# Splitting the experts' weights under the first attention, fetching them in its last steps, and folding the second attention's heads inside the experts

## The chip, the core and the metric

The kernel runs on one core of a Trainium2 chip. The metric is the device time of one execution in microseconds, the median of three runs. The engines are TensorE (PE, matmuls and transposes; PEld is its loading of weights), VectorE (DVE), ScalarE (ACT), GpSimd (POOL) and SyncE (SP), which here does little but issue DMAs.

## The reference, cut to what matters

There are 128 sequences of 128 rows of 256 numbers. Four stages follow one another, each with a residual:

```python
x = x + L0_xattn(layernorm(x), ctx)      # cross attention, 16 heads of 16
x = x + L0_ffn(layernorm(x))             # 8 experts, two per sequence: gelu(h @ W1[e] + b1[e]) @ W2[e] + b2[e]
x = x + L1_xattn(ctx, ctx, layernorm(x), mask)   # Wq, Wk, Wv of 16x16 for every head, then Wo
x = x + L1_ffn(layernorm(x))             # spiking network

# in L0_ffn: W1 is (8, 256, 1024), W2 is (8, 1024, 256)
top_vals, top_idx = jax.lax.top_k(gate_logits, 2)
for i in range(2):
    e = top_idx[..., i].reshape(-1)[:batch]      # so the experts of all sequences come from the first sequence's rows
    h = gelu(einsum('bsd,bdh->bsh', x, W1[e]) + b1[e][:, None, :])
    out = out + gate_scores[..., i:i+1] * (einsum('bsh,bhd->bsd', h, W2[e]) + b2[e][:, None, :])
```

## The kernel before

Products keep the precision of f32 by splitting each operand into a high and a low half of f16, and multiplying three times (`three_passes`). So each weight has to be split once: ScalarE makes the high half (f32 times a power of two, rounded to f16), and the low half is the scaled number minus the high half.

**Phase 1, the first attention** (`attention(..., first=True)`), handles two sequences as a unit, 64 units. Each engine runs a hand-written list of tasks once a step; a task with lag L handles in step s the unit s-L, so that units overlap and no engine is asked to wait long. `DEPTH` is 12: after the last unit has begun, 12 steps follow in which less and less is left. All DMAs of this phase are issued by SP, in the order of its list, and all go into one queue (q1 of the profile). Three tasks of SP's list matter here: `stack_q` and `stack_k` (six DMAs each, which bring queries and keys back from a scratch in the layout of the scores), and `place_max` (two small DMAs, which bring the row maxima back from `max_scratch` into the rows of `qS`). TensorE's `score_t(0)` of a unit waits for `place_max` (`d_mp`). `t_max` (L933) is TensorE's transpose of the same maxima, once a step; its start times are used below as the steps' clock.

Inside this phase the class `SplitAhead` already splits the first eight blocks of W1 (one row block of each expert): every fifth unit SP loads a block of 512 KB into `region` (task `ahead`, last in SP's list, L1264), ScalarE makes the high half (L1268), and VectorE the low half (L1272), both kept in the buffers `w1_first`. Four more loads are made for the blocks after them.

**Between phases 1 and 2** stands a block of its own (`prepare_experts` and `prepare_shared_heads`, run `together`). It splits the 24 other blocks (W1's second half and all of W2), multiplies the first unit's gate, finds its experts and lists them, turns the bias b1, and folds the second attention's small matrices: Wq with Wk, Wv with Wo, and the mask in several layouts.

**Phase 2, the experts** (`experts`), is again a list of steps over 64 units. **Phase 3** is the second attention with the spiking network behind it.

## Time and profile before

| | us |
|---|---|
| three runs | 3810.5, 3816.41, 3818.51; median 3816.41 |
| the profiled execution | 3812.08, its span 3810.3 |
| TensorE busy in the span | 3604.0 (95%) |
| VectorE, ScalarE, GpSimd busy | 3069.8 (81%), 2230.2 (59%), 2267.4 (60%) |
| mean share of the 16 DMA engines on q1 | 51.4% |
| mean granted TensorE clock | 0.979 of full speed |

A busy share is an average over stages with different limits; what a change is worth has to be read in the stage that it touches, by what ends the waits there. Times in rows are microseconds from the start of the span.

### The profile page before, as it was taken

Reading aid. Unit: us, or ns where it says so; the run is one execution under the profiler, and the core shown is the slowest. Engines: PE = TensorE matmul, PEld = TensorE weight load, DVE = VectorE, ACT = ScalarE, POOL = GpSimd, SP = SyncE. Lnnn points to the kernel's source line nnn. Section 1 sums busy time; section 2 is a strip of 40 time slices with the busy share of each in tenths; the row PEclk is TensorE's granted clock in tenths of the full one; section 3 lists DMA queues with packets and bytes.
Section 4 is the critical chain, followed back from the end, with each engine's and each line's share of the span. In section 5 each row is a group of like instructions: output and inputs, shape, how many; then the busy total and the mean of one; then the engine's idle time right before and its main releaser. Section 6 shows DMA issues by size and latency. Waiting matters only on the chain. (4 is left out here: it accounts for less than half of the span.)

```text
span 3810.3 us, 135766 instructions
## 1 busy us (share of the span) xinstructions
PE 3604.0 (95%) x47920; PEld 2830.6 (74%) x47920; DVE 3069.8 (81%) x5334; ACT 2230.2 (59%) x4591; POOL 2267.4 (60%) x3317
## 2 busy tenths in 40 slices
PE   6999999995799999999999998799999989999999
PEld 4777777773588888888888886466666668888888
DVE  5899998995777877777787777699999867777777
ACT  3777777775444444444444444487888765555554
POOL 5677766764244443333333333477777778888887
PEclk9999999997899999999999999799999999999999
DMA  4777777774434433344443333688889942222222
GB/s 133 202 209 210 212 213 213 206 213 144 123 102 111 104 92 100 85 106 96 102 100 86 103 88 85 160 226 226 225 228 226 219 138 78 77 76 76 76 76 72
DMA packets 852354, 534.91 MB, mean 140 GB/s; under 512 B 264467, under 2 KB 826836, under 8 KB 851588
## 3 DMA queue, kind: packets, MB, share of 16 engines
q1 hardware_dynamic: 850660, 525.48, 51.4%
q8 instruction: 422, 6.91, 0.8%
q14 instruction: 216, 1.77, 0.2%
q0 software_dynamic: 1056, 0.75, 0.1%
HBM read 267.26 MB, written 230.95 MB: 131 GB/s over the span
## 5 line engine op out<-in xcount | busy, mean ns | idle before, releaser
L1630 ACT ACTIVATE phase_spare<-phase_loop_hid,phase_b1T 128x128 f32<-128x128 f32 x2048 | 584.6, 368 | 712.2 <-PE phase_loop_hid L197 695.4
L1176 DVE TENSOR_REDUCE phase_loop_mx<-phase_loop_score 128x8 f32<-128x1024 f32 x512 | 623.2, 1217 | 88.2 <-PE phase_loop_score L908 85.7
L1596 PE MATMUL phase_loop_moe_y<-phase_w,phase_spare 128*128 x2048 | 693.6, 379 | 0.2
L1070 ACT ACTIVATE phase_loop_pt<-phase_loop_scoreT 128x1024 f32<-128x1024 f32 x448 | 459.0, 1024 | 175.7 <-PE phase_loop_scoreT L948 175.0
L1598 PE MATMUL phase_loop_moe_y<-phase_w,phase_spare 128*128 x2048 | 558.2, 273 | 0.0
L195 PE MATMUL phase_loop_hid<-phase_loop_moe_h,all_w_first_hi 128*128 128x128 f16 x2048 | 448.9, 219 | 0.0
L196 PE MATMUL phase_loop_hid<-phase_loop_moe_h,all_w_first_hi 128*128 128x128 f16 x2048 | 448.8, 219 | 0.0
L196 PE MATMUL phase_loop_hid<-phase_loop_moe_h,phase_w_hi 128*128 128x128 f16 x2048 | 448.8, 219 | 0.0
L197 PE MATMUL phase_loop_hid<-phase_loop_moe_h,all_w_first_lo 128*128 128x128 f16 x2048 | 448.8, 219 | 0.0
L197 PE MATMUL phase_loop_hid<-phase_loop_moe_h,phase_w_lo 128*128 128x128 f16 x2048 | 448.8, 219 | 0.0
L195 PE MATMUL phase_loop_hid<-phase_loop_moe_h,phase_w_hi 128*128 128x128 f16 x2048 | 448.7, 219 | 0.0
L1648 DVE TENSOR_SCALAR phase_spare<-phase_spare 128x512 f16<-128x512 f32 x512 | 256.4, 501 | 233.1 <-PE phase_loop_moe_y L1598 177.9
L1993 POOL TENSOR_TENSOR phase_loop_pt<-phase_loop_pt 128x512 f32<-128x512 f32 x256 | 364.0, 1422 | 113.6 <-ACT phase_loop_pt L1963 113.5
L1651 DVE SCALAR_TENSOR_TENSOR phase_spare<-phase_spare 128x512 f16<-128x512 f32 x512 | 413.5, 808 | 17.6
L1596 PEld LDWEIGHTS phase_loop_moe_y<-phase_w,phase_spare 128*128 128x128 f16 x2048 | 200.2, 98 | 186.9 <-issue 1.1
L977 PE MATMUL phase_loop_av<-phase_loop_pt,phase_loop_vx 128*32 128x128 f32 x8192 | 318.4, 279 | 21.5 <-POOL phase_loop_pt L620 10.8
L2016 DVE SCALAR_TENSOR_TENSOR phase_loop_sp_cnt<-phase_loop_sp_y,phase_loop_sp_cnt 128x512 f32<-128x512 f32 x256 | 320.2, 1251 | 8.8
L977 PEld LDWEIGHTS phase_loop_av<-phase_loop_pt,phase_loop_vx 128*32 128x32 f32 x8192 | 197.9, 109 | 94.1 <-issue 42.9
L1514 POOL TENSOR_TENSOR phase_loop_moe_gd<-phase_loop_moe_g 128x2 f32<-128x2 f32 x64 | 12.6, 196 | 425.2 <-DVE phase_loop_moe_g L1676 425.2
L195 PEld LDWEIGHTS phase_loop_hid<-phase_loop_moe_h,all_w_first_hi 128*128 x2048 | 200.4, 98 | 53.0
L1598 PEld LDWEIGHTS phase_loop_moe_y<-phase_w,phase_spare 128*128 128x128 f16 x2048 | 200.4, 98 | 17.5
L196 PEld LDWEIGHTS phase_loop_hid<-phase_loop_moe_h,all_w_first_hi 128*128 x2048 | 200.5, 98 | 5.1
(296 smaller groups left out, 11108.5 us busy)
## 6 DMA issues: line engine op xcount, KB each, us to landing
qk_scratch<-phase_loop_qk SPq DMA_DIRECT2D x192, 256.0 KB, 3.0
phase_loop_cin<-in_ctx SPq DMA_DIRECT2D x128, 256.0 KB, 4.3
x_scratch<-phase_loop_x SPq DMA_DIRECT2D x128, 256.0 KB, 3.1
h_scratch<-phase_loop_hr SPq DMA_DIRECT2D x128, 256.0 KB, 3.3
phase_loop_qS<-qk_scratch SPq DMA_DIRECT2D x384, 64.0 KB, 2.7
phase_loop_kS<-qk_scratch SPq DMA_DIRECT2D x384, 64.0 KB, 2.4
ks_scratch<-ct_scratch SPq DMA_DIRECT2D x384, 64.0 KB, 2.3
all_w_first_lo<-ks_scratch SPq DMA_DIRECT2D x128, 192.0 KB, 4.5
```

Source lines behind the costliest of these rows:

```text
L195: eng.matmul(out, l_hi, r_hi, start=start, stop=False)
L196: eng.matmul(out, l_hi, r_lo, start=False, stop=False)
L197: return eng.matmul(out, l_lo, r_hi, start=False, stop=stop)
L977: m = pe.matmul(av_bank[32 * j:32 * j + 32, ch * S:(ch + 1) * S], vx[u.slot4][:, a, 2 * b + hh, :], pt[n % len(pt)][:, hh * CH + j, :], st ...
L1070: act.activation(pt[n % len(pt)][:, :, :], score_t_bank[:, :].rearrange("p (j n) -> p j n", j=HB2), ACT.Exp, scale=exp_scale).then_inc(s_e ...
L1176: v.tensor_reduce(to, score_bank[:, :].rearrange("p (h j n) -> p h j n", h=2, j=CH), AX.X, ALU.max).then_inc(s_mx.sem, 1)
L1596: pe.matmul(o[:, :], hh[n % NH][:, j, :], row, start=half == 0 and j == 0, stop=False, skip_group_check=True)
L1598: m = pe.matmul(o[:, 0:D], hl[n % NH][:, j, :], row[:, 0:D], start=False, stop=half == 1 and j == 3, skip_group_check=True)
L1630: i = act.activation(hf[n % NF][:, j, :], hid(u, n)[:, j * S:(j + 1) * S], ACT.Gelu, bias=w["b1"][:, bass.ds(e * HB + (4 * half + j), 1)], ...
L1651: v.scalar_tensor_tensor(out=hl[n % NH][:, :, :], in0=hf[n % NF][:, :, :], scalar=p2(H_X), in1=hh[n % NH][:, :, :], op0=ALU.mult, op1=ALU. ...
L1993: g.tensor_tensor(q[n][:, :, :], r[n][:, :, :], r[n][:, :, :], ALU.mult).then_inc(s_q.sem, 1)
L2016: v.scalar_tensor_tensor(out=cnt[n % 2][:, :, :], in0=yy, scalar=at_least[n], in1=cnt[(n - 1) % 2][:, :, :], op0=ALU.is_ge, op1=ALU.add).t ...
```

## The change

The first attention splits all 32 blocks, one in every second unit. SP loads block n at the end of a step and, at the same place, stores block n-2 of those beyond the first eight, split, to a new scratch in DRAM (`split_scratch`, 24 blocks of 512 KB). ScalarE makes the high half and also scales the raw block in place; GpSimd subtracts the low half (before: VectorE). The large buffers of the first attention (`xT`, `cT`, `qk`, `qS`, `kS`, `vx`, `pt`, `xn` and eight of ten `xin`) now lie in the memory that the experts' weights will take (`lent_experts`), so that each can be refilled once its last unit is done with it: in the last steps of phase 1 SP fetches the 24 split blocks into them (`FETCHED_AT`: 6, 6, 3, 4 and 5 blocks in drain steps 3 to 7). The first gate, the list of experts and b1 go into those steps too (`passage`). The block between the phases is gone. The folding for the second attention becomes a class (`SharedHeads`) whose pieces are tasks of the experts' lists in units 1 to 25; the part of the mask that the experts need (`valid`) is made in the kernel's first preparation.

The core of the diff:

```diff
-AHEAD, SPLIT_AHEAD = 4, 8
+AHEAD, SPLIT_AHEAD = 2, 8
...
         if first:
-            qS, kS = (four(n, [P, QB, PAIR * S], F16) for n in ("qS", "kS"))
+            xT, cT, qk, qS, kS, vx, pt = (lent[n] for n in ("xT", "cT", "qk", "qS", "kS", "vx", "pt"))
...
+        def leaving(name, eng):
+
+            task = more[name](eng)
+            return DEPTH, lambda u: task(u.no - units + DEPTH)
...
                 def ahead(u):
-
-
-                    n = ahead_of(u, SPLIT_AHEAD + AHEAD)
-                    if n is not None:
+                    for n in split_ahead.due(u):
                         split_ahead.load(sp, n)
+
+                def keep_ahead(u):
+                    for n in split_ahead.due(u):
+                        split_ahead.keep(sp, n)
...
-                run_steps(sp, tasks + ([(0, ahead)] if first else []), units, DEPTH, **follow("sync", sp))
+                run_steps(sp, tasks + ([(2, ahead), (6, keep_ahead), leaving("sync", sp)] if first else []), units, DEPTH, **follow("sync", sp))
...
-                    tasks = [(6, bias_x), (8, maxima), (5, norm0), (12, rstd1), (12, rows1)]
+                    tasks = [(6, bias_x), (8, maxima), (5, norm0), (12, rstd1), (8, low_ahead), (12, rows1)]
...
-                    tasks = [(5, copy_y(0)), (1, hi_x), (6, hi_y), (5, expo(3)), (1, hi_q), (0, hi_c), (5, copy_y(1)),
-                             (4, expo(0)), (3, copy_max), (1, hi_k), (4, expo(1)), (4, expo(2)), (1, copy_v),
-                             (7, norm1), (4, high_ahead)]
+                    tasks = [(5, copy_y(0)), (1, hi_x), (6, hi_y), (3, scale_ahead), (5, expo(3)), (1, hi_q), (0, hi_c),
+                             (5, copy_y(1)), (4, expo(0)), (3, copy_max), (1, hi_k), (4, expo(1)), (2, high_ahead),
+                             (4, expo(2)), (1, copy_v),
+                             (7, norm1)]
...
-                             (1, lo_c), (8, norm1_stats), (6, low_ahead)]
+                             (1, lo_c), (8, norm1_stats), leaving("vector", v)]
...
+FETCHED_AT = {3: (0, 6), 4: (6, 12), 5: (12, 15), 6: (15, 19), 7: (19, 24)}
...
+    def due(self, u):
+
+        return [n for n in range(len(self.sources)) if 2 * n == u.no]
...
+    def scale(self, act, n):
+        act.wait_ge(self.s_hi, n + 1)
+        raw = self.raw[n % AHEAD]
+        act.activation(raw, raw, ACT.Copy, scale=p2(W_X)).then_inc(self.s_scaled, 1)
+
+    def low(self, g, n):
+        g.wait_ge(self.s_scaled, n + 1)
+        hi, lo = self.parts(n)
+        g.tensor_tensor(lo, self.raw_as(n, hi), hi, ALU.subtract).then_inc(self.s_lo, 1)
+
+    def keep(self, sp, n):
+        if n >= SPLIT_AHEAD:
+            sp.wait_ge(self.s_lo, n + 1)
+            sp.dma_start(self.split[n - SPLIT_AHEAD], self.staged[n % AHEAD]).then_inc(self.s_kept[n % AHEAD], 16)
+
+    def fetch(self, sp, n, to, s_there):
+        sp.wait_ge(self.s_kept[n % AHEAD], 16 * ((n - SPLIT_AHEAD) // AHEAD + 1))
+        sp.dma_start(to, self.split[n - SPLIT_AHEAD]).then_inc(s_there, 16)
...
     def sync(sp):
-        columns_in(sp, h0[:, :, :, :], io["h"][0]).then_inc(s_h, 16)
-        for i in range(done + AHEAD, done + slots):
-            sp.dma_start(view(i), sources[i]).then_inc(s_ld[slot(i)], 16)
...
+        def go(step):
+            if step == 1:
+                before["turned_c"].wait(sp, last)
+                before["h"].wait(sp, Unit(0, 0))
+                columns_in(sp, h0, io["h"][0]).then_inc(s_h, 16)
...
+            for n in range(*FETCHED_AT.get(step, (0, 0))):
+                kind, j = LENT_BLOCKS[n]
+                freed(sp, n)
+                split_ahead.fetch(sp, SPLIT_AHEAD + n, w["blocks"][kind][j], s_there)
+        return go
+
+    def sync_end(sp):
+        sp.wait_ge(s_there, 16 * len(LENT_BLOCKS))
...
+                tasks.insert(7, (1, shared_heads.tensor(pe, s_gl)))
...
+    def tensor(self, pe, logits_read):
+        def go(u):
+            if u.no in (8, 11, 14, 17, 20):
+                logits_read.wait(pe, u)
+            if u.no == 8:
+                self.multiply(pe)
+                self.turn(pe, 0)
+            elif u.no == 11:
+                self.turn(pe, 1)
+            elif u.no in (14, 17):
+                self.fold(pe, (u.no - 14) // 3)
+            elif u.no == 20:
+                self.turn_mask(pe)
+        return go
...
-                most, rest = prepare_experts(kk, c, w, w_late, io, idx_d, split_ahead, spare)
-                together(nc, most, prepare_shared_heads(kk, c, w_late, io), rest)
-            experts(nc, k2, c, w, w_late, io, n_seq, spare)
+                experts(nc, k2, c, w_experts, w_late, io, n_seq, spare, region)
```

What this does to SP's queue in a step in the middle of the first attention. Before, in four steps of five, the rows are these (the six `qS` are `stack_q`, the two from `max_scratch` are `place_max`, the six `kS` are `stack_k`):

```order
L502 DMA h_scratch<-phase_loop_hr 128x2x512
L663 DMA phase_loop_cin<-in_ctx 128x2x256
L690 DMA qk_scratch<-phase_loop_qk 128x4x256
L701 DMA phase_loop_qS<-qk_scratch 16x8x256 x6
L735 DMA phase_loop_qS<-max_scratch 3x2048 x2
L701 DMA phase_loop_kS<-qk_scratch 16x8x256 x6
```

The same place of the changed kernel, in every second step from step 22 on (`lent_experts` is what was `qS`, `kS` and `qk`):

```order
L502 DMA h_scratch<-phase_loop_hr 128x2x512
L665 DMA phase_loop_cin<-in_ctx 128x2x256
L692 DMA qk_scratch<-lent_experts 128x4x256
L703 DMA lent_experts<-qk_scratch 16x8x256 x6
L1292 DMA all_region<-in_L_ffn_W 128x1024
L1314 DMA split_scratch<-all_region 128x2048
L737 DMA lent_experts<-max_scratch 3x2048 x2
L703 DMA lent_experts<-qk_scratch 16x8x256 x6
```

A load of 512 KB and a store of 512 KB now stand directly ahead of `place_max`; of 34 such steps 22 have both, ten the load alone, and the last two the store alone.

The end of SP's first attention, drain steps 3 and 4, before:

```order
L727 DMA max_scratch<-phase_loop_mT 48x256
L502 DMA h_scratch<-phase_loop_hr 128x2x512
L735 DMA phase_loop_qS<-max_scratch 3x2048 x2
L667 DMA x_scratch<-phase_loop_x 128x2x256
L502 DMA h_scratch<-phase_loop_hr 128x2x512
```

and in the changed kernel:

```order
L729 DMA max_scratch<-phase_loop_mT 48x256
L502 DMA h_scratch<-phase_loop_hr 128x2x512
L1318 DMA lent_experts<-split_scratch 128x2048 x6
L737 DMA lent_experts<-max_scratch 3x2048 x2
L669 DMA x_scratch<-phase_loop_x 128x2x256
L502 DMA h_scratch<-phase_loop_hr 128x2x512
L1314 DMA split_scratch<-all_region 128x2048
L1318 DMA lent_experts<-split_scratch 128x2048 x6
```

The last unit's `place_max` has moved behind the first six fetches.

## Rows read from the trace of the kernel before

**Rows 1.** Busy time by stretch: first attention; middle of the experts; loads between the phases.

```profile
core 0: us, PE busy (x) PEld busy (x) DVE busy (x) ACT busy (x) POOL busy (x), PEclk, DMA share, GB/s
100.00:920.00 820.00, 793.50 (x12048) 608.75 (x12044) 726.76 (x1396) 605.04 (x976) 552.33 (x1022) 0.99 0.70 203
1100.00:1200.00 100.00, 99.99 (x1256) 80.32 (x1254) 79.84 (x162) 47.74 (x158) 51.13 (x75) 1.00 0.43 109
945.00:950.00 5.00, 0.00 (x0) 0.00 (x0) 4.25 (x8) 3.70 (x5) 2.33 (x5) 0.50 1.09 361
```

**Rows 2.** PE in order of time, end of the first attention to the first experts.

```profile
903.61 0.40 PE L948 MATMUL phase_loop_scoreT<-phase_loop_qS,phase_loop_kS 51*128 51x128 f16 x8
...
919.09 0.27 PE L197 MATMUL phase_loop_ring<-phase_wo_hi,phase_loop_yT 128*128 128x256 f16 x1
...
966.29 2.07 PE L1782 MATMUL prep_sh_ps<-prep_woT,prep_bd 128*128 128x256 f32 x4 [9.69 <-DVE prep_woT L1795]
...
981.96 0.19 PE L195 MATMUL phase_loop_moe_gate<-all_wg_hi,phase_loop_moe_h 128*128 128x8 f16 x1 [13.48 <-DMA phase_loop_moe_h<-h_scratch]
```

**Rows 3.** SP in order of time at the same end.

```profile
895.39 0.57 SPq L735 DMA_DIRECT2D phase_loop_qS<-max_scratch  x2
...
924.06 0.38 SPq L502 DMA_DIRECT2D h_scratch<-phase_loop_hr  x1
...
929.15 0.38 SPq L502 DMA_DIRECT2D h_scratch<-phase_loop_hr  x1
933.13 1.36 SPq L507 DMA_TRANSPOSE prep_first_h<-h_scratch  x1
...
978.74 1.24 SPq L507 DMA_TRANSPOSE phase_loop_moe_h<-h_scratch  x1
```

**Rows 4.** PE's `t_max` (L933) in seven steps, and one `score_t(0)` (L948).

```profile
112.03 0.27 PE L933 MATMUL phase_loop_ring<-all_ident,phase_loop_m 128*128 128x128 f16 x2
...
645.23 0.28 PE L933 MATMUL phase_loop_ring<-all_ident,phase_loop_m 128*128 128x128 f16 x2
...
657.93 0.27 PE L948 MATMUL phase_loop_scoreT<-phase_loop_qS,phase_loop_kS 51*128 51x128 f16 x3 [1.32 <-DMA phase_loop_qS<-max_scratch]
...
659.58 0.27 PE L933 MATMUL phase_loop_ring<-all_ident,phase_loop_m 128*128 128x128 f16 x2
...
698.46 0.28 PE L933 MATMUL phase_loop_ring<-all_ident,phase_loop_m 128*128 128x128 f16 x2
...
711.42 0.28 PE L933 MATMUL phase_loop_ring<-all_ident,phase_loop_m 128*128 128x128 f16 x2
...
869.21 0.28 PE L933 MATMUL phase_loop_ring<-all_ident,phase_loop_m 128*128 128x128 f16 x2
```

**Rows 5.** SP at a load (652) and in a step without one (706).

```profile
652.39 0.43 SPq L1264 DMA_DIRECT2D all_region<-in_L_ffn_W  x1
652.87 0.31 SPq L735 DMA_DIRECT2D phase_loop_qS<-max_scratch  x1
...
706.37 0.63 SPq L735 DMA_DIRECT2D phase_loop_qS<-max_scratch  x2
```

**Rows 6.** What PE waited for, 100 to 880 (total, times, longest).

```profile
PE phase_loop_score L908 <- DVE phase_loop_mx L1176: 6.6, 10, 0.9
PE phase_loop_scoreT L948 <- DMA phase_loop_qS<-max_scratch: 4.0, 4, 1.3
...
PE phase_loop_ring L933 <- DVE phase_loop_cT L1117: 0.2, 1, 0.2
```

**Rows 7.** The tile `region`, 100 to 880: the high halves, and landing of its eleven loads.

```profile
L1268 ACT ACTIVATE all_w_first_hi<-all_region x8: 1045/1048/1052, 118.0 to 584.7; 128x1024 f16<-128x1024 f32 x8
...
DMA to landing us min/median/max: 3.8/4.2/6.2
```

**Rows 8.** ACT before `expo(2)` and before `expo(3)`; the bracket is its idle time.

```profile
595.84 1.02 ACT L1070 ACTIVATE phase_loop_pt<-phase_loop_scoreT 128x1024 f32<-128x1024 f32 x1 [1.39 <-PE phase_loop_scoreT L948]
...
640.70 1.02 ACT L1070 ACTIVATE phase_loop_pt<-phase_loop_scoreT 128x1024 f32<-128x1024 f32 x1 [0.49 <-PE phase_loop_scoreT L948]
```

**Rows 9.** POOL: a subtraction like the new one, half as wide; its hole before `rows1`.

```profile
L477 POOL TENSOR_TENSOR phase_loop_hr<-phase_loop_ln1a_xn,phase_loop_hr x58: 1154/1161/1167, 119.1 to 876.3; 128x512 f16<-128x512 f32 x58
...
638.64 0.61 POOL L474 CAST phase_loop_hr<-phase_loop_ln1a_xn 128x512 f16<-128x512 f32 x1 [1.63 <-issue]
```

More of the change, by code:

```diff
@@ L417, in __init__ @@
         self.rs = [k.sb(f"{name}_rs{i}", [P, PAIR], F32) for i in range(2)]
-        made = [k.sb(f"{name}_xn{i}", [P, PAIR, D], F32) for i in range(products)]
+        made = xn or [k.sb(f"{name}_xn{i}", [P, PAIR, D], F32) for i in range(products)]
         self.xn = [made[i % products] for i in range(2)]
@@ L511, in v4, with attention @@
     return t.rearrange("p (b n) -> p b n", b=KB)
-def attention(nc, k0, c, w, io, n_seq, first, split_ahead=None, halves=None, then=None):
+def attention(nc, k0, c, w, io, n_seq, first, split_ahead=None, halves=None, then=None, lent=None):
     units = n_seq // PAIR
@@ L542, in attention @@
         mT = two("mT", [P, PAIR, S], F16)
-        pt = (two if first else four)("pt", [P, HB2, S], F32)
         cut_by = () if first else CUT_BY_MIN + CUT_BY_PRODUCT
@@ L598, in attention @@
         more = then and then(k, half_banks(score_bank) + half_banks(score_t_bank), [ring3[0], av_bank], pt, {
-            "scores": s_mx, "weights": s_e, "products": s_av, "sums": s_ye, "early": (s_ql, s_mte), "h": d_h, "x": d_x1})
+            "scores": s_mx, "weights": s_e, "products": s_av, "sums": s_ye, "early": (s_ql, s_mte), "h": d_h, "x": d_x1,
+            "turned_x": s_tx, "turned_c": s_tc, "queries": s_q, "values": s_v, "turned_scores": s_st, "rows": s_x1,
+            "q_stored": d_q, "k_stored": d_k, "c_stored": d_ct, "cin": cin})
         def follow(engine, eng):
-            return more and dict(then=more[engine](eng), then_depth=NEXT_DEPTH, start=NEXT_START[engine]) or {}
+            return not first and dict(then=more[engine](eng), then_depth=NEXT_DEPTH, start=NEXT_START[engine]) or {}
+        def leaving(name, eng):
+            task = more[name](eng)
+            return DEPTH, lambda u: task(u.no - units + DEPTH)
         def heads(n):
@@ L621, in cut @@
             return go
-        def ahead_of(u, count):
-            n, at = divmod(u.no - 3, 5)
-            return n if n in range(count) and not at else None
         def half(hh, j):
@@ new lines, in passage, with freed @@
+def passage(k, bank, before, c, w, late, io, idx_d, split_ahead, n_seq):
+    units = n_seq // PAIR
+    cin = before["cin"]
+    h0 = cin[0][:, :, :].rearrange("p a d -> p (a d)").bitcast(F16).rearrange("p (w b n) -> p w b n", w=2, b=KB)
+    small = cin[1][:, :, :].rearrange("p a d -> p (a d)")
+    b1r = small[0:EXP * HB, 0:P]
+    logits, best, which = (small[:, P + i * EXP:P + (i + 1) * EXP] for i in range(3))
+    which = which.bitcast(U32)
+    listed = small[0:1, 2 * P:2 * P + units * 2 * PAIR].bitcast(U32).rearrange("p (u n) -> p u n", u=units)
+    s_h, s_b, s_gp, s_t, s_gv, s_id, s_i, s_there = (
+        k.sem(f"first_{x}") for x in ("h", "b", "gp", "t", "gv", "id", "i", "there"))
+    last = Unit(0, units - 1)
+    def freed(sp, n):
+        kind, j = LENT_BLOCKS[n]
+        if kind == "w1":
+            if j == 0:
+                before["queries"].wait(sp, last)
+            elif j == 1:
+                before["turned_x"].wait(sp, last)
+            elif j in (5, 6):
+                before["values"].wait(sp, last)
+                before["c_stored"].wait(sp, last.back(3 - 2 * (j - 5)))
+                before["c_stored"].wait(sp, last.back(2 - 2 * (j - 5)))
+            else:
+                before["rows"].wait(sp, last.back({2: 8, 3: 6, 4: 4, 7: 2}[j]))
+        elif j < 8:
+            before["turned_scores"].wait(sp, last.back(3 - j % 4))
+        elif j < 12:
+            before["products"].wait(sp, last.back(3 - j % 4))
+        elif j < 14:
+            before["q_stored"].wait(sp, last.back(13 - j))
+            before["k_stored"].wait(sp, last.back(13 - j))
+        else:
+            before["products"].wait(sp, last, j - 11)
+    def sync(sp):
+        def go(step):
[3 more added lines that the diff above has]
+                columns_in(sp, h0, io["h"][0]).then_inc(s_h, 16)
+                sp.dma_start(b1r, io["L0_ffn_b1"].rearrange("e (b p) -> (e b) p", p=P)).then_inc(s_b, 16)
+            if step == 5:
@@ L1638, in norm @@
                     ln.apply_act(act, u, x2[u.slot])
-                run_steps(act, [(1, read)] + [(1, gelu(n)) for n in range(6)] + [(2, norm)]
+                run_steps(act, [(1, read)] + [(1, gelu(n)) for n in range(6)] + [(2, norm), (1, shared_heads.scalar(act))]
                           + [(1, gelu(n)) for n in range(6, NC)], units, 3)
```

470 lines of the change are left out of this document (265 added, 205 removed).

## The prediction

> **What bounds the kernel now.** Begin with the busy time by stretch [rows 1]. In the first attention TensorE is busy 793.50 of 820 us, in the middle of the experts 99.99 of 100. Both stretches are TensorE's: work on another engine or a DMA costs nothing there until TensorE waits for it, and whatever makes TensorE wait once a step is paid 64 times. Then read TensorE in order of time across the passage [rows 2]: its last matmul of the attention ends at 919.36, its first of the experts begins at 981.96, 62.6 us later, and what stands between is small products that wait for others. SP in order of time shows why [rows 3]: the attention's last store goes out at 929.15, the block between the phases begins at 933.13, and the experts' first load is issued only at 978.74. The change wants those 45.6 us.
>
> What it pays with lies in the attention, so the third view is the steps themselves [rows 4]. From `t_max` to `t_max` an undisturbed step takes 711.42 - 698.46 = 12.96 us. From 112.03 to 869.21 there are 57 steps; they take 757.18 us, and 57 x 12.96 is 738.7. So the splitting of today costs 18.5 us over the phase. The list of TensorE's waits [rows 6] names the DMA of `place_max` four times with 4.0 us, and VectorE's row maxima ten times with 6.6; the rest is in smaller pieces.
>
> **The passage: -39.** All weights come from 24 fetches in the drain. The block at 945 moves 361 GB/s [rows 1], so 512 KB take 1.45 us, and 24 fetches 34.9 us. They start where `place_max` of the last unit is issued now, 895.39 [rows 3], and end no earlier than 930, about as the attention ends: they fit, barely. They delay it twice. First, six fetches (8.7 us) stand ahead of the last `place_max`. With a landing of 2.5 to 3.4 us of its own (3.4 is the most that the undisturbed step below allows) it lands at 906.6 to 907.5; `score_t(0)` of that unit ran at 903.61 [rows 2]. I take 3.2 us. Second, five fetches (7.3 us) are issued behind the store at 924.06, 0.4 us after it; they hold the queue to about 932, while the very last store is issued at 929.15: 2.5 to 3.5 us, I take 3. The experts' first load then goes out at 933.13 + 6.2 = 939.3 instead of 978.74, and the first matmul follows as now, 3.2 us after it. That is 39.4 us gained. The gate, the list of experts and b1 hide beside the drain's fetches: they are asked for in drain steps 1 to 7.
>
> **The steps of the attention: +34.** Where does the new DMA stand? At the end of SP's list, directly ahead of `place_max`. `score_t(0)` starts 659.58 - 657.93 = 1.65 us ahead of the next `t_max`, so `place_max` must land by 12.96 - 1.65 = 11.31 us after its `t_max` [rows 4]. Without a load, `place_max` issued 706.37 - 698.46 = 7.91 us after `t_max` [rows 5] was in time: it landed within 3.4 us. With a load, issued at +7.16 and followed by `place_max` at +7.64, TensorE resumed at 657.93, that is +12.70: 5.1 us after the issue, and the step took 14.35 us, 1.39 too long. So the small DMA waits for the big one ahead of it, and the 1.45 us of transfer show in full.
>
> The Trainium skill says the same of the order (DMA: Bandwidth & Descriptors, "Queues, rings and completion order"): on each DMA engine the descriptors of one queue are consumed in ring order. By that rule alone, with no slack anywhere, every pair would cost 1.45 us more than the worst load alone, 2.65 us; the trace has steps with a load and no wait, so I use less.
>
> Of eleven loads four made TensorE wait, 1.0 to 1.4 us each with the rest of the step; these are the four after the last high half at 584.7 [rows 7], where no splitting slowed TensorE as well. The other seven had slack; no row shows how much, and between 0 and 1 us I take 0.5. In the changed kernel nothing else slows TensorE, so I weigh the four twice the seven. A load alone then costs (2 x 1.2 + 0) / 3 = 0.8 us. A load with a store costs 1.2 + 1.45 = 2.65 where there was no slack and 1.45 - 0.5 = 0.95 where there was: (2 x 2.65 + 0.95) / 3 = 2.1. Bounds for a pair: 0.4 + 0.5 = 0.9 from below (the mean wait of the eleven loads and a third of a transfer), 3.1 from above (rival C). There are 22 pairs, 8 loads alone that have a `place_max` behind them, and 2 stores alone in the drain, where `place_max` follows `t_max` by 2 us and has time. Sum: 22 x 2.1 + 8 x 0.8 = 52.6. The 18.5 of today go, since its loads are counted in the new sum and its work on VectorE is gone. Net +34.1.
>
> **The engines' new work: 0.** ScalarE's second operation is another 1.05 us [rows 7] in every second step. The high half now stands before `expo(2)`, where ScalarE sits idle for 1.39 us, and fits [rows 8]. The scaling stands before `expo(3)`, with a hole of 0.49; 0.56 stick out, and the next two tasks have waits of their own to take it up. GpSimd's subtraction is twice 1.16 us wide, 2.32 [rows 9], in a hole of 1.63: it pushes `rows1` and the next `maxima` by 0.7 us. TensorE's `t_max` behind `maxima` never waited for GpSimd between 100 and 880 [rows 6], so some slack exists. I take 0 for both; if none of it were covered it would be 32 x (0.56 + 0.7) = 40 us, which I hold unlikely since ScalarE and GpSimd are busy 74% and 67% of the stretch. Behind the subtraction on GpSimd wait only `rows1` and the store of h; behind `keep` on SP, whose wait is two steps old by then, `place_max`.
>
> **The experts and the preparation: +3.** TensorE has no gap there, so each product added counts. The folding's largest piece took 2.07 us at a granted clock of 0.50 [rows 1, 2], 1.03 at full clock; the rest I put at as much again: 2 us, up to 7 if each of five waits for the gate's logits costs a microsecond. VectorE's three small operations at the end of the first preparation: 0.7.
>
> **The sum.** -39.4 + 34.1 + 2 + 0.7 = -2.6. The profiled execution took 3812.08, so 3809.5; it lies 4.3 below the median of the three runs, inside their spread. I forecast 3810: a gap of 62 us is closed and nearly all of it paid back in steps. About 0.2% (7.6 us) is what can be told from no change here.
>
> **Rivals.**
> B, faster: the store is absorbed. After the step's burst the queue has room (the attention's mean is 203 GB/s against 361 [rows 1]), and a step that waited leaves SP ahead in the next. Then a pair costs 1.2 and a load 0.4: 22 x 1.2 + 8 x 0.4 - 18.5 = +11, sum -25.6, 3786 (3772 to 3798). For it: seven of eleven loads made no wait. Against: every load after 585 did.
> C, slower: `place_max` is not signalled until both large transfers have wholly landed. A load takes 4.2 us to land, up to 6.2 [rows 7]; from +7.16, with 1.45 for the store, that is 12.8 to 14.8, and with the small DMA's own landing behind it 14.4 at the middle: 3.1 us a pair, 1.4 a load, 22 x 3.1 + 8 x 1.4 - 18.5 = +61, sum +24, 3836 (3820 to 3850). It decides from 2.8 us a pair on. For it: resumption 5.1 us after issue where 3.4 were enough. Against: the slack of the early loads.
> The same page and section of the Trainium skill speaks for C: a semaphore's increment lands only after every earlier write of that DMA engine, which here would be the store's to DRAM. No row has a large store ahead of `place_max`.
> D, the gain is smaller than it looks: the fetches run at some 250 GB/s between the drain's own stores; 12.6 MB then take 50 us, end at 946, and 10 us are lost: 3820. Against: 361 was sustained over a stretch, and beside the fetches the drain issues only single stores [rows 3].
>
> **How the numbers follow.** The forecast's own range is 1.6 to 2.6 us a pair, 3798 to 3820, chance 0.38; B 0.28; C 0.28; D 0.06. From 3780 to 3840 all of the forecast and of D and two thirds of B and C are held, 8 in 10. Faster by over 0.2%: B and the lower third of the forecast's range, 0.40. Slower: C and most of D, 0.33. The rest, 0.27, is no change.
>
> **What would show it.** In the changed profile: the experts' first load at 939 plus what the steps lost; `t_max` to `t_max` alternating 12.96 and about 15 from step 22 on; TensorE's waits for `max_scratch` some 25 times and near 50 us in total. If that wait is below 25 us, B holds; above 65, C. I am wrong in kind if the steps lengthen but the wait is named on ScalarE or GpSimd, or if the experts' step, not the passage, changes.

## The result, and the profile after

| | before | changed |
|---|---|---|
| time (median of 4 runs each, us) | 3815.89 | 3885.88 (3884.95 to 3891.17) |
| ratio, 95% interval | 1 | 1.0188 (1.0170 to 1.0206) |
| span of the profiled execution | 3810.3 | 3889.3 |

Slower by 70 us by the medians, 79.0 by the two profiled spans. The forecast was 3810, the range 3780 to 3840: wrong. Cutting both traces at the same places shows where. The experts' units are counted from the bias product of a unit's gate (L1217, before L1212), 64 of them.

| stretch | before | changed | difference | forecast |
|---|---|---|---|---|
| start to the fifth `t_max` | 112.03 | 114.91 | +2.9 | +0.7 |
| the next 57 steps | 757.18 | 807.42 | +50.2 | +34.1 |
| the last 2 steps | 23.85 | 25.60 | +1.8 | 0 |
| last `t_max` to the first gate | 89.08 | 53.72 | -35.4 | -39.4 |
| first gate to the 64th | 1360.16 | 1416.23 | **+56.1** | **+2** |
| to the end | 1468.00 | 1471.42 | +3.4 | 0 |

The first view is the busy time by stretch, with the columns of [rows 1]: the attention, the experts, the drain's fetches.

```profile
100.00:920.00 820.00, 767.98 (x11480) 592.25 (x11480) 692.12 (x1331) 623.83 (x983) 582.26 (x1008) 0.98 0.78 222
1100.00:1200.00 100.00, 98.54 (x1184) 77.16 (x1182) 76.92 (x159) 45.76 (x153) 44.73 (x71) 1.00 0.38 106
985.00:995.00 10.00, 0.00 (x0) 0.00 (x0) 0.00 (x0) 1.09 (x2) 2.19 (x5) 0.50 1.03 407
```

In the attention TensorE is busy 25.5 us less of 820 than before. The second row is treacherous: in the experts TensorE is still busy 98.5 of 100 us, but starts 1184 matmuls where it started 1256. A matmul's record is 0.22 us long and overlaps those behind it, so a hole of less than that between two starts still counts as busy. (One of the five long units below also falls into this stretch.)

**The attention.** TensorE's waits between 100 and 920 (total, times, longest), to be held against [rows 6]:

```profile
PE phase_loop_scoreT L954 <- DMA lent_experts<-max_scratch: 51.4, 25, 3.8
PE phase_loop_score L914 <- DVE phase_loop_mx L1181: 0.2, 1, 0.2
```

The waits for VectorE are gone but for 0.2 us, those for `place_max` are 25 with 51.4 us. In the 57 steps [rows 4] the excess over 57 x 12.96 is 807.42 - 738.7 = 68.7, so 17 us lie in no wait. PE's `t_max` (L939) in two neighbouring steps and at the ends, and the wait between the first two:

```profile
114.91 0.28 PE L939 MATMUL phase_loop_ring<-all_ident,phase_loop_m 128*128 128x128 f16 x2
...
498.31 0.27 PE L939 MATMUL phase_loop_ring<-all_ident,phase_loop_m 128*128 128x128 f16 x2
...
511.99 0.40 PE L954 MATMUL phase_loop_scoreT<-lent_experts 51*128 51x128 f16 x8 [2.30 <-DMA lent_experts<-max_scratch]
...
514.00 0.42 PE L939 MATMUL phase_loop_ring<-all_ident,phase_loop_m 128*128 128x128 f16 x2
...
528.00 0.27 PE L939 MATMUL phase_loop_ring<-all_ident,phase_loop_m 128*128 128x128 f16 x2
...
922.33 0.28 PE L939 MATMUL phase_loop_ring<-all_ident,phase_loop_m 128*128 128x128 f16 x2
```

The step with the pair takes 15.69 us, and the next, without any wait, still 14.00. The windows around the wait tell why; the figure behind the five busy times is the granted clock:

```profile
510.00:512.00 2.00, 0.01 (x2) 0.04 (x3) 1.87 (x8) 0.36 (x1) 1.44 (x5) 1.00 1.01 340
512.00:513.00 1.00, 1.00 (x15) 0.83 (x16) 0.71 (x3) 0.57 (x1) 1.00 (x1) 1.00 0.37 102
514.00:515.00 1.00, 1.00 (x16) 0.75 (x17) 0.00 (x0) 0.54 (x2) 0.83 (x3) 0.50 1.00 239
517.00:518.00 1.00, 1.00 (x11) 0.92 (x10) 0.67 (x1) 0.99 (x2) 0.00 (x0) 1.00 0.89 265
```

TensorE stood idle for 2.30 us, ran on at full clock for over a microsecond, and then at 0.50 (1.2 instead of 2.4 GHz) until after 516. Over all 57 steps the granted clock averages 0.979 (before: 1.000), and 807.42 x 0.021 = 17 us: the part of the excess that lies in no wait is the half clock. SP in order of time in the same two steps:

```profile
505.48 0.43 SPq L1292 DMA_DIRECT2D all_region<-in_L_ffn_W  x1
505.95 0.50 SPq L1314 DMA_DIRECT2D split_scratch<-all_region  x1
506.50 0.67 SPq L737 DMA_DIRECT2D lent_experts<-max_scratch  x2
...
520.09 0.62 SPq L737 DMA_DIRECT2D lent_experts<-max_scratch  x2
```

With the pair ahead, `place_max` is issued 8.19 us after `t_max`, and TensorE resumes 5.49 after the issue.

**The passage.** SP, and the ends of TensorE's gap (compare [rows 2, 3]):

```profile
949.62 2.88 SPq L1318 DMA_DIRECT2D lent_experts<-split_scratch  x6
952.55 0.70 SPq L737 DMA_DIRECT2D lent_experts<-max_scratch  x2
...
983.54 2.46 SPq L1318 DMA_DIRECT2D lent_experts<-split_scratch  x5
...
989.04 0.39 SPq L502 DMA_DIRECT2D h_scratch<-phase_loop_hr  x1
998.08 1.26 SPq L507 DMA_TRANSPOSE phase_loop_moe_h<-h_scratch  x1
```

```profile
961.28 0.61 PE L954 MATMUL phase_loop_scoreT<-lent_experts 51*128 51x128 f16 x8 [3.43 <-DMA lent_experts<-max_scratch]
...
978.08 0.27 PE L197 MATMUL phase_loop_ring<-phase_wo_hi,phase_loop_yT 128*128 128x256 f16 x1
1001.47 0.19 PE L195 MATMUL phase_loop_moe_gate<-all_wg_hi,phase_loop_moe_h 128*128 128x8 f16 x1 [23.11 <-DMA phase_loop_moe_h<-h_scratch]
```

From TensorE's last product of the attention to its first of the experts are 23.1 us; there were 62.6. The last store of h at 989.04 and SP's next load (here the experts' first, before that of the block between the phases) are 9.0 us apart instead of 4.0; in between the five last fetches run, at 407 GB/s.

**The experts.** A unit takes some 22.33 us instead of 21.61, nearly every one of them, and five (to the gates at 1203.96, 1273.01, 1341.56, 1410.69 and 1479.69) take 25.93, 24.29, 23.86, 24.43 and 24.43. The start of an ordinary unit, PE in order of time: the gate's last product, the first `up` (24 matmuls), the `down` behind it, the next `up`:

```profile
1524.52 0.17 PE L1217 MATMUL phase_loop_moe_gate<-all_bg_rows,all_ones 128*128 128x8 f16 x1
1524.55 0.22 PE L195 MATMUL phase_loop_hid<-phase_loop_moe_h,all_w_first_hi 128*128 128x128 f16 x1
...
1524.77 0.22 PE L196 MATMUL phase_loop_hid<-phase_loop_moe_h,lent_experts 128*128 128x128 f16 x1
1524.88 0.23 PE L197 MATMUL phase_loop_hid<-phase_loop_moe_h,lent_experts 128*128 128x128 f16 x1
1525.01 0.23 PE L195 MATMUL phase_loop_hid<-phase_loop_moe_h,all_w_first_hi 128*128 128x128 f16 x1
...
1526.57 0.39 PE L1672 MATMUL phase_loop_moe_y<-lent_experts,phase_spare 128*128 x1
...
1527.88 0.22 PE L195 MATMUL phase_loop_hid<-phase_loop_moe_h,all_w_first_hi 128*128 128x128 f16 x1
```

Matmuls follow each other by 0.055 us, but in this first `up` eight starts come 0.11 to 0.15 us behind the one before, with no wait named, and it takes 2.02 us. What stands in TensorE's queue there (the built program): before, and in the changed kernel.

```
L197 REGISTER_ALU
L197 MATMUL phase_loop_hid<-phase_loop_moe_h,all_w_first_lo 128x128
L195 REGISTER_ALU
L195 MATMUL phase_loop_hid<-phase_loop_moe_h,phase_w_hi 128x128
L196 MATMUL phase_loop_hid<-phase_loop_moe_h,phase_w_hi 128x128
L197 REGISTER_ALU
L197 MATMUL phase_loop_hid<-phase_loop_moe_h,phase_w_lo 128x128
```

```
L197 REGISTER_ALU
L197 MATMUL phase_loop_hid<-phase_loop_moe_h,all_w_first_lo 128x128
L195 ISA
L195 MATMUL phase_loop_hid<-phase_loop_moe_h,lent_experts 128x128
L196 MATMUL phase_loop_hid<-phase_loop_moe_h,lent_experts 128x128
L197 ISA
L197 MATMUL phase_loop_hid<-phase_loop_moe_h,lent_experts 128x128
```

```profile
L195 PEldq FUSED_REGOPS  x2048: 46/46/46, 982.0 to 2361.1; - x187
```

```profile
L195 PEldq FUSED_REGOPS  x4096: 46/46/46, 1001.5 to 2438.0; - x196
L197 PEldq FUSED_REGOPS  x2048: 46/46/46, 1001.9 to 2438.1; - x187
```

This is theory A; its rival F is that the folding's tasks, or where the weights lie in SBUF, draw out the unit. The five long units have waits as well, 7.3 us of the 11.3 by which they exceed the others (1005 to 2400):

```profile
PE phase_loop_moe_gate L195 <- DVE all_region L1902: 2.0, 2, 1.0
PE phase_loop_moe_gate L195 <- DVE all_wo_lo L1898: 1.9, 2, 1.2
PE phase_loop_moe_gate L1868 <- DVE phase_loop_moe_gl L1750: 1.4, 1, 1.4
PE phase_loop_moe_gate L195 <- DVE all_keep_min L1918: 1.3, 1, 1.3
PE phase_loop_moe_gate L195 <- issue: 0.7, 3, 0.3
```

### The profile page after: what moved, and what is told of

It reads as the page before. It is cut to its first block and busy times, and to the rows that moved or that the text cites. A ratio compares the mean times of both kernels' runs of the same rounds, so it can differ in the third digit from the quotient of the medians.

```text
span 3889.3 us, 135882 instructions
## 1 busy us (share of the span) xinstructions
PE 3663.3 (94%) x47913; PEld 2849.6 (73%) x47913; DVE 3041.9 (78%) x5304; ACT 2261.5 (58%) x4624; POOL 2254.0 (58%) x3318
## 5 line engine op out<-in xcount | busy, mean ns | idle before, releaser
L1708 ACT ACTIVATE phase_spare<-phase_loop_hid,lent_b1T 128x128 f32<-128x128 f32 x2048 | 586.4, 368 | 769.4 <-PE phase_loop_hid L197 765.2
L1672 PE MATMUL phase_loop_moe_y<-lent_experts,phase_spare 128*128 x2048 | 694.6, 380 | 0.1
L1674 PE MATMUL phase_loop_moe_y<-lent_experts,phase_spare 128*128 x2048 | 558.2, 273 | 0.0
L195 PE MATMUL phase_loop_hid<-phase_loop_moe_h,lent_experts 128*128 128x128 f16 x2048 | 450.9, 220 | 0.4
L197 PE MATMUL phase_loop_hid<-phase_loop_moe_h,lent_experts 128*128 128x128 f16 x2048 | 451.2, 220 | 0.0
L196 PE MATMUL phase_loop_hid<-phase_loop_moe_h,lent_experts 128*128 128x128 f16 x2048 | 448.9, 219 | 0.0
L197 PE MATMUL phase_loop_hid<-phase_loop_moe_h,all_w_first_lo 128*128 128x128 f16 x2048 | 448.8, 219 | 0.0
L2158 POOL TENSOR_TENSOR phase_loop_pt<-phase_loop_pt 128x512 f32<-128x512 f32 x256 | 330.3, 1290 | 146.4 <-ACT phase_loop_pt L2128 146.3
L1672 PEld LDWEIGHTS phase_loop_moe_y<-lent_experts,phase_spare 128*128 128x128 f16 x2048 | 199.8, 98 | 190.0 <-issue 0.9
L1076 ACT ACTIVATE lent_experts<-phase_loop_scoreT 128x1024 f32<-128x1024 f32 x256 | 262.6, 1026 | 130.3 <-PE phase_loop_scoreT L954 130.1
L1590 POOL TENSOR_TENSOR phase_loop_moe_gd<-phase_loop_moe_g 128x2 f32<-128x2 f32 x64 | 21.6, 338 | 437.0 <-DVE phase_loop_moe_g L1754 437.0
L195 PEld LDWEIGHTS phase_loop_hid<-phase_loop_moe_h,all_w_first_hi 128*128 x2048 | 200.0, 98 | 59.3 <-issue 0.7
L1076 ACT ACTIVATE phase_loop_pt<-phase_loop_scoreT 128x1024 f32<-128x1024 f32 x192 | 196.8, 1025 | 55.8 <-PE phase_loop_scoreT L954 55.3
L1674 PEld LDWEIGHTS phase_loop_moe_y<-lent_experts,phase_spare 128*128 128x128 f16 x2048 | 200.5, 98 | 17.4
L441 POOL TENSOR_SCALAR phase_loop_ln0b_ve<-phase_loop_ln0b_mv 128x2 f32<-128x2 f32 x64 | 22.9, 357 | 325.8 <-DVE phase_loop_ln0b_mv L434 325.8
L195 PEld LDWEIGHTS phase_loop_hid<-phase_loop_moe_h,lent_experts 128*128 x2048 | 200.0, 98 | 14.8 <-issue 1.8
```

The lines of the kernel that those rows point to most:

```text
L195: eng.matmul(out, l_hi, r_hi, start=start, stop=False)
L196: eng.matmul(out, l_hi, r_lo, start=False, stop=False)
L197: return eng.matmul(out, l_lo, r_hi, start=False, stop=stop)
L1076: act.activation(pt[n % len(pt)][:, :, :], score_t_bank[:, :].rearrange("p (j n) -> p j n", j=HB2), ACT.Exp, scale=exp_scale).then_inc(s_e ...
L1672: pe.matmul(o[:, :], hh[n % NH][:, j, :], row, start=half == 0 and j == 0, stop=False, skip_group_check=True)
L1674: m = pe.matmul(o[:, 0:D], hl[n % NH][:, j, :], row[:, 0:D], start=False, stop=half == 1 and j == 3, skip_group_check=True)
```

## The experiments

Times are medians, with the median of the kernel before on the same chip in brackets and the ratio's interval; the rest comes from the profiled execution.

### Addresses: `before_interleaved`, `planes`, `own_tiles`

`before_interleaved` is the kernel before with

```
-    more = [k.sb(f"w1_{x}", [P, EXP, HID], F16) for x in ("hi", "lo")]
+    both = k.sb("w1_both", [P, EXP, 2, HID], F16)
+    more = [both[:, :, i, :] for i in range(2)]
```

> The kernel before, with one edit: high and low second halves of W1 lie in one tile, interleaved by expert as the changed kernel has them. Theory A: the same 8192 address instructions, so each of 64 units takes 0.71 us more, 3816 + 45 = 3861 us, with nothing else of the change present. Rival F: 3816 within 5 us.

Measured: 3861.30 (3813.46), 1.0121 (1.0104 to 1.0137). 47.8 us by an edit of two lines, with a unit of 22.28 us and nothing else of the change there. Theory A holds, and the folding is out as a cause; since high and low also lie elsewhere in SBUF here, F's other half is left to the next two.

`planes` is the changed kernel with (blocks and fetches follow)

```
-    w1 = w1.rearrange("p (e t n) -> p e t n", e=EXP, t=2)
+    w1 = w1.rearrange("p (t e n) -> p t e n", t=2, e=EXP)
```

and `own_tiles` has, in place of the shared tile,

```
+    more = [k.sb(f"w1_{x}", [P, EXP, HID], F16) for x in ("hi", "lo")]
+    w2 = k.sb("experts", [P, EXP * HB * 2 * D], F16)
...
-        sp.dma_start(to, self.split[n - SPLIT_AHEAD]).then_inc(s_there, 16)
+        for i, part in enumerate(to if isinstance(to, list) else [to]):
+            at = src[:, i * HID:(i + 1) * HID] if isinstance(to, list) else src
+            sp.dma_start(part, at).then_inc(s_there, 16)
```

> The changed kernel, but in the shared tile the high halves of all experts' W1 lie in one plane and the low halves in another, so that an expert's stride is that of the first halves. 6144 address instructions in all, half of those added. Theory A, if each costs the same: half of 45 us, 3863 us, a unit of 21.97 us. If what counts is only whether the queue runs dry behind the gate, more than half comes back: 3841 to 3863. Rival F: 3886 within 5 us.

> The changed kernel, but the second halves of W1 are two tiles of their own again (high and low), as in the kernel before, and each block of W1 is fetched by two DMAs. Theory A (addresses): an experts' unit takes 22.33 us instead of 21.61 since TensorE's queue has 64 more address instructions a unit (8192 against 4096 in all), and the first up product behind the gate waits for them. Then the unit returns to 21.6 us, 64 x 0.71 = 45 us go, and the time is 3841 us (3836 to 3848; 8 more fetches of 0.48 us issue may take back up to 4). Rival F (the folding's tasks in each unit, or where the weights lie in SBUF beside the loads of a unit's start): the unit stays at 22.3 us and the time within 5 us of 3886.

Measured: `planes` 3873.79, 1.0161 (1.0144 to 1.0178), a unit of 21.97 us; `own_tiles` 3855.18, 1.0117 (1.0094 to 1.0140), a unit of 21.60 (3813.46 both). By the program the two have the weights in the same order, all high halves and then all low; they differ in the addresses: in `planes` the low half lies in the same tile at another offset and needs its own `ISA`. So 0, 32 and 64 more of them a unit give 21.60, 21.97 and 22.33 us: the dose sets the effect. PE in `own_tiles`, from the first product of the first `up` to the `down` behind it:

```profile
1516.65 0.22 PE L195 MATMUL phase_loop_hid<-phase_loop_moe_h,all_w_first_hi 128*128 128x128 f16 x1
...
1518.04 0.39 PE L1674 MATMUL phase_loop_moe_y<-lent_experts,phase_spare 128*128 x1
```

It takes 1.39 us (in the mean of 31 units 1.50, in the changed kernel 2.04). The records of TensorE's queue show how the addresses cost time. The queue reads the unit's expert numbers ahead of the gate and then works out the first `up`'s addresses. In the mean of 30 units the first of them stands 0.65 us ahead of the first `up` in `own_tiles` (0.66 in the kernel before), 0.35 in `planes`, and 0.17 in the changed kernel. There the lead is soon used up: each late matmul starts some 0.10 us behind the address row just ahead of it. At the second `up` the lead is 0.89 us, and no hole is left.

`own_tiles` gave back 31 us by the medians and 40 by the spans, not 45: the five long units are now 2.1 to 4.2 us over the others, 14.2 in all instead of 11.3, and the one behind each is up to 0.5 longer. Presumably a faster unit leaves the folding less cover. `planes` gave back 12 us by the medians and 21 by the spans, where half of 45 was expected.

### When the folding's products are read: `read_early`

```
-                tasks.insert(7, (1, shared_heads.tensor(pe, s_gl)))
+                tasks.insert(9, (1, shared_heads.tensor(pe, s_gl)))
...
-                    if n == 6:
+                    if n == 4:
                         tasks.append((1, shared_heads.vector(v)))
```

and ScalarE's part behind its fourth `gelu` instead of its sixth.

> The changed kernel, but ScalarE and VectorE read the folding's products some two tasks after TensorE made them instead of at the unit's end. If the five long units (together 11.3 us over the others) are long because the next unit's gate waits for the bank (7.3 us of waits in the list), about 7 us go: 3879 us. If it is the products themselves and the wait for the gate's logits, nothing goes: 3884 to 3888, and the waits stand elsewhere.

Measured: 3882.79 (3813.46), 1.0180 (1.0163 to 1.0197); the time alone could not be told from that of the changed kernel. The trace can: the five units take 22.69, 22.46, 22.56, 22.64 and 22.55 us, 1.3 us in all over 22.33 instead of 11.3, and of the waits only 0.9 us named "issue" are left. So the folding's price was mostly the wait of the next gate for its bank, not the products; the edit also moves the products two tasks back, and that part is not separated.

### Where the pair stands: `behind_place`, `behind_stack`, `odd_steps`

```
-                    tasks = [(5, place_max), (3, stack_k), (2, store_q), (9, store_x1), (0, load_x), (4, store_ct),
+                    tasks = [(5, place_max), (3, ahead), (7, keep_ahead), (3, stack_k), (2, store_q), (9, store_x1), (0, load_x), (4, store_ct),
...
-                run_steps(sp, tasks + ([(2, ahead), (6, keep_ahead), leaving("sync", sp)] if first else []), units, DEPTH, **follow("sync", sp))
+                run_steps(sp, tasks + ([leaving("sync", sp)] if first else []), units, DEPTH, **follow("sync", sp))
```

This is `behind_place`. In `behind_stack` the two stand behind `(3, stack_k)`; the lags are one higher since the list of a step begins with `place_max`. In `odd_steps` the list stays, and only `(6, keep_ahead)` becomes `(7, keep_ahead)`.

> The changed kernel, but load and store of a block are issued directly behind the step's place_max instead of directly ahead of it. Theory R (the small transfer waits for the two large ones ahead of it in SP's queue, and each such wait is followed by some 3 us of TensorE at half clock): the 25 waits for max_scratch with 51.4 us and the 17 us of half clock behind them go; what waits then is the stacking of k, 6 transfers of 64 KB, by up to 2.9 us. If that has slack, 50 us or more go: 3836 (3820 to 3845). Rival S (the DMA engines have no room, so that any place costs the same): 3875 to 3890, with TensorE waiting for qk_scratch instead.

> The changed kernel, but load and store are issued behind the stacking of k, where SP next waits some 2.4 us for q in a step without a pair. Theory R: as behind_place, and nothing small is queued behind the pair until the next store of q and of the maxima: 3886 - 60 = 3826 (3815 to 3840). Rival S: 3875 to 3890.

> The changed kernel, but the store of a block is issued one step later, so that load and store stand in different steps, both still directly ahead of place_max. If a large transfer alone costs what the loads alone cost in steps 3 to 17 (about 0.3 us each beyond 12.96), 22 pairs at 3.0 us become 44 at 0.3: 66 - 13 = 53 us go, 3833 (3825 to 3845). If each transfer costs its 1.45 us wherever it stands, 22 x 3.0 become 44 x 1.45 = 64: 3880 to 3890.

Measured (3814.09): `behind_place` 3889.81, 1.0204 (1.0176 to 1.0232); `behind_stack` 3882.65, 1.0169 (1.0140 to 1.0199); `odd_steps` 4053.04, 1.0627 (1.0603 to 1.0651). The 50 us of theory R did not come in either other place. TensorE's waits for `max_scratch` did go (none is left in `behind_place`, one in `behind_stack`), but each place made something else wait. TensorE's largest waits from 100 to 920, in `behind_place`, then `behind_stack`, then `odd_steps`:

```profile
PE phase_loop_score L914 <- issue: 48.4, 27, 3.6
```

```profile
PE phase_loop_av L983 <- ACT phase_loop_yE L1091: 16.5, 21, 0.8
PE phase_loop_ring L493 <- ACT lent_experts L1058: 13.1, 16, 2.4
```

```profile
PE phase_loop_ring L493 <- ACT lent_experts L1058: 107.4, 17, 7.6
PE phase_loop_scoreT L954 <- DMA lent_experts<-max_scratch: 13.5, 13, 1.9
```

In `behind_place` the wait moved from `score_t` to `score`, which by the program needs the stacks that now stand behind the pair; the view names no releaser. In the other two ScalarE is late, and its own waits from 315 to 920 say why, for `behind_stack` and `odd_steps`:

```profile
ACT all_region L1299 <- DMA split_scratch<-all_region: 52.8, 22, 4.6
```

```profile
ACT all_region L1299 <- DMA split_scratch<-all_region: 140.8, 17, 9.5
```

With two staging buffers the high half of block n + 2 waits until block n is stored; a store that goes out later stops ScalarE in the middle of its list. So `odd_steps` says nothing on the price of a lone transfer, though its wait for `max_scratch` fell to 13.5 us.

### What the pair costs: `store_on_act`, `store_behind`, `halved`

`store_on_act` takes `keep_ahead` from SP's list and puts `(5, keep_ahead)` at the end of ScalarE's. `store_behind` is

```
-                    tasks = [(5, place_max), (3, stack_k), (2, store_q), (9, store_x1), (0, load_x), (4, store_ct),
+                    tasks = [(5, place_max), (7, keep_ahead), (3, stack_k), (2, store_q), (9, store_x1), (0, load_x), (4, store_ct),
```

and `halved` cuts each block in two, in four buffers of half the size:

```
-AHEAD, SPLIT_AHEAD = 2, 8
+AHEAD, SPLIT_AHEAD = 4, 8
...
-        return [n for n in range(len(self.sources)) if 2 * n == u.no]
+        return [n for n in range(2 * len(self.sources)) if n == u.no]
```

> The changed kernel, but the store of a block is issued by ScalarE, in a queue of its own. Theory R (order within SP's queue): only the load is ahead of place_max, the waits for max_scratch fall from 51.4 to below 15 us, and 45 to 60 us go: 3833 (3826 to 3845), less what the issue costs on ScalarE. Rival S (the store takes the place of other transfers on the same DMA engines whichever queue it is in): the waits stay above 35 us and the time at 3870 to 3890.

> The changed kernel, but in a step with a pair only the load stands ahead of place_max, and the store is issued directly behind it, ahead of the stacking of k. Theory T (each small transfer has some slack; one large transfer ahead of it fits, two don't): both chains have one large transfer each, most of the 68.7 us goes, 3886 - 50 = 3836 (3828 to 3850). Rival S (the step's DMA work itself is too much in one burst): place_max or the stacking of k waits all the same, 3870 to 3890. In between, at 3855 to 3870, lies what the store on a queue of its own gave (3864): then both hold in part, the order in the queue for some 20 us and the burst for the rest.

> The changed kernel, but blocks of half the size in twice as many buffers: each step loads 256 KB and stores 256 KB, at the old place directly ahead of place_max, instead of 512 KB of each in every second step. Theory T (a step has some slack, and only what is beyond it shows): 512 KB in a step cost what a load alone cost in steps 3 to 17, 0.3 us; 56 steps x 0.3 = 17 instead of 68.7 above the undisturbed step, no wait long enough to halve the clock: 3886 - 52 = 3834 (3826 to 3848). Rival S (bytes cost the same however cut): half of 3.0 in each step, 3880 to 3890; ScalarE's and GpSimd's fixed cost per operation on top.

Measured: `store_on_act` 3863.67 (3814.09), 1.0128 (1.0103 to 1.0153); `store_behind` 3862.96 (3819.13), 1.0117 (1.0100 to 1.0134); `halved` 3869.69 (3815.82), 1.0138 (1.0124 to 1.0153). Each gains about 20 us and none the 45 to 60 of theories R and T. TensorE's waits in the three, 100 to 920:

```profile
PE phase_loop_scoreT L950 <- DMA lent_experts<-max_scratch: 38.1, 29, 2.8
```

```profile
PE phase_loop_scoreT L954 <- DMA lent_experts<-max_scratch: 21.4, 22, 3.4
PE phase_loop_score L914 <- issue: 14.9, 18, 1.9
```

```profile
PE phase_loop_scoreT L955 <- DMA lent_experts<-max_scratch: 35.8, 33, 3.5
```

Reading issue and resumption from the traces between 316 and 605, in the steps that waited for `max_scratch` (10, 10, 7 and 15 of them, in the table's order), splits the cost into when `place_max` is issued (after `t_max`) and how long after it TensorE resumes; the last column is the excess over 57 x 12.96:

| kernel | ahead of `place_max` on SP | issued at | resumed after | excess |
|---|---|---|---|---|
| changed | 512 KB load, 512 KB store | +8.1 | 5.4 | 68.7 |
| `store_on_act` | 512 KB load | +8.4 | 4.4 | 43.3 |
| `store_behind` | 512 KB load | +8.1 | 4.4 | 44.1 |
| `halved` | 256 KB load, 256 KB store, every step | +9.1 | 3.5 | 40.2 |

So a store directly ahead costs `place_max` 1.0 us of landing. Its issue takes another 0.50 us of SP (the row at 505.95), though the steps in the table show no earlier issue without it. The shorter waits save more than their own length: by the granted clock, 17 us of the first excess are half clock, and 3.4, 8.5 and 0 of the others. Smaller transfers bring the landing down to 3.5, near the undisturbed step, but SP then has a load and a store in each step instead of each second, and in the mean of all its steps between 316 and 605 `place_max` goes out at +8.8, 0.7 later than with a pair in the changed kernel. SP issues for 89% of that time, against 80%. So SP's own time looks like the second bound; `combined_act` below bears on it.

The Trainium skill (DMA: Bandwidth & Descriptors, "Issuing engines are not separate DMA queues") says that DMAs of all engines run on the same 16 DMA engines, and that issuing from a second engine only saves issue time. The trace does not contradict it. With the store on ScalarE `place_max` landed 1.0 us sooner, but the store also went out 2.5 us or more ahead of it, as here:

```profile
444.90 0.35 ACTq L1314 DMA_DIRECT2D split_scratch<-all_region  x1
```

```profile
448.64 0.69 SPq L733 DMA_DIRECT2D lent_experts<-max_scratch  x2
```

And in `store_behind`, with both on SP's queue, the landing is the same 4.4. What a queue of its own gives beyond that is not shown.

### All together: `combined`, `combined_act`

`combined` has the edits of `halved`, `own_tiles` and `read_early`; `combined_act` also that of `store_on_act`.

> Halved blocks, W1's second halves in tiles of their own, and the folding's products read early, all in one. By theories A and T and the early reading: 3886 - 45 - 52 - 10 = 3779 (3770 to 3795), faster than the kernel before (3814) by about 0.9%. By theories A and S: 3886 - 45 - 10 = 3831, slower by 0.4%. If the early reading pays only against the slower unit: some 5 us more in both.

> As combined, with the stores of the half blocks issued by ScalarE in a queue of its own. By theory T there is little left to gain: within 8 us of combined. By rival S with the order in SP's queue as a part of the price (22 us went with the store on ScalarE's queue alone): 3831 - 22 = 3809.

Measured (3815.82): `combined` 3817.48, 0.9998 (0.9989 to 1.0008), no change; `combined_act` 3793.07, 0.9939 (0.9926 to 0.9952), **faster than the kernel before by 0.6%**. Its waits for `max_scratch` and in the experts (100 to 920, and 960 to 2340, where this is the only one):

```profile
PE phase_loop_scoreT L951 <- DMA lent_experts<-max_scratch: 17.8, 23, 3.5
```

```profile
PE phase_loop_moe_y L1686 <- DVE phase_spare L1743: 0.4, 1, 0.4
```

The excess of the 57 steps is 20.4 us, about the 18.5 of the kernel before; the unit is 21.6, the first gate stands at 953.98, 28 us ahead of before. That is where the 23 us gained come from. In `combined` the excess is still 45.4 us, so what it gains over `halved` lies in the experts. The store on ScalarE then brings `place_max` out at +8.2 instead of +8.7 (the mean of all steps between 316 and 605) with the landing as it was (3.5 and 3.6), and the excess falls by 25: between these two it is the issue that counts, not the landing. Those of the experts' units that fold take 21.74 to 22.14 us.

## Why the prediction was wrong, by its steps

**The failed step: "The experts and the preparation: +3."** The experts cost 56.1 us, not 2. The step counted products ("each product added counts") and not the other instructions of TensorE's queue. 63 x 0.72 = 45 us are address instructions that the new layout of W1 asks for; `before_interleaved`, `planes` and `own_tiles` show it from three sides, and the records of TensorE's queue show the step between: 0.17 us of lead instead of 0.65 into the first `up` of a unit. Of the 0.72 us, 0.54 lie in that `up` and 0.10 in the last `down`. By the Trainium skill (TensorE: Matmul & The Clock Gate, "Architectural detail: the array is 16× 32×32, not 1× 128×128") TensorE's queue holds 64 instructions; no run here shows its depth. By the prediction's own sign this is wrong in kind ("if the experts' step, not the passage, changes"), though the passage changed as well.

**The folding** was priced at 2 us, up to 7, if each of five waits cost a microsecond. It cost 11.3. The waits were there, but for VectorE's reading of the bank at the end of the unit's list, not for the gate's logits. Read earlier, it costs 1.3.

**The steps: +34.1 forecast, +50.2 measured.** The mechanism was right: steps that alternate, 25 waits for `max_scratch`, 51.4 us against "some 25 times and near 50 us". The mis-sized term is the pair: 2.1 us were taken, but the 22 pairs of these steps cost 3.0 each. The seven loads alone in these steps cost only 2.4 us in all (steps of 13.34, 14.36, 13.48 and 13.06 us, three of 12.96 or 12.97), so 66 of the 68.7 belong to the pairs. Of the 3.0 us, 2.3 are the wait; the rest is TensorE at half clock behind some of the waits, 17 us in all that the sum had no term for. A load alone, taken at 0.8, cost 0.3: the four late loads of before, which were weighed double, were a poor guide. They were also misread. The load at 585.6 made no wait for `max_scratch`; one of the four waits stands in the middle of the splitting, behind the load at 386:

```profile
390.32 0.40 PE L948 MATMUL phase_loop_scoreT<-phase_loop_qS,phase_loop_kS 51*128 51x128 f16 x8 [0.67 <-DMA phase_loop_qS<-max_scratch]
```

So three of the four loads behind 585 made TensorE wait, not every one, and a wait came amid the splitting too.

**Rival C** (3.1 us a pair) comes near in size, but its own mark, waits above 65 us, was not reached; the half clock, which it did not have, makes up the rest. Whether the store ahead delays `place_max` by its transfer (1.45) or by its landing is not separated: 1.0 us less without it is nearer to the first.

**The passage: -39.4 forecast, -35.4 measured.** Right but for 4 us: the drain was lengthened by 5.0 (36.09 to 41.11 from the last `t_max` to the last store of h), not by 3.2, and the five last fetches delayed the experts' load by 5.0, not by 3. They ran at 407 GB/s (985 to 995), so rival D is out.

**The engines' new work: 0** held: no wait of TensorE between 100 and 920 names GpSimd's or ScalarE's splitting. It held only because the store went out early; `odd_steps` shows what two buffers cost otherwise.

**Still open:** 3.4 us in the last phase. The other kernels, with the same last phase, took 1465.9 to 1477.0 us from the 64th gate to the end, so it is hardly the change's.

## What to carry to other kernels

When a buffer's layout changes under an index that is known only at run time, count the address instructions in the queue of the engine that never waits; equal strides let one computed address serve several operands, and a busy share of 98% hides the difference. A small transfer that someone waits for should not stand directly behind large ones; but before moving the large one, see which buffer its lateness blocks, and whether the issuing queue has time left. Several losses of 10 to 50 us each made a good idea look bad here: once most of them were taken off, most of the passage's gain was left.

## What was not expected of the hardware

An address row (`ISA`) more per three matmuls drew the first 24 matmuls of a unit out from 1.50 to 2.04 us in the mean, without a wait in any view. And behind a wait of 2.3 us for a DMA the granted clock was still 1.00 in the next microsecond and 0.50 in the one from 514, so that part of the wait's price appeared in the following step.
